# Cluster stage of a decoder kernel: exponential from the scores, the cap one pass later, the sigmoid as a tangent that GpSimd finishes

### Which function is being tuned?

```python
def _L1_xattn_ref(X, C, sim_alpha, sim_beta):
    sim = sigmoid(sim_beta + sim_alpha * einsum('bkd,btd->bkt', C, X))
    max_idx = argmax(sim, axis=1)
    mask = one_hot(max_idx, K, axis=1)
    sim_out = sim * mask
    agg = einsum('bkt,btd->bkd', sim_out, X) + C
    denom = sum(mask, axis=-1, keepdims=True) + 1.0
    out = einsum('bkt,bkd->btd', sim, agg / denom)
    return X + out

x = x + _L1_xattn_ref(layernorm(x), ctx_1024, sim_alpha, sim_beta)
```

### What does the change do?

The exponential is taken from the score bank with the factor and the bias applied by ScalarE, and is scaled by 2^-40 through its bias; the cap becomes a minimum in the pass that adds one (now 2^-40), so that VectorE's multiplying and capping pass is gone. The mask and the column of ones carry the factor 2^-40 and its inverse. The sigmoid is written as 0.5 tanh(x/2) + 0.5: ScalarE takes the tangent, and GpSimd multiplies and adds, in place, ahead of its `own` additions of the same pair.

```diff
--- before.py
+++ after.py
@@ -51,7 +51,8 @@
 EPS = 1e-5
 MAGIC = 1.5 * 2.0 ** 23
 NEG = -1e30
-EXP_CAP = 87.0
+W_CAP = 2.0 ** 126
+ONE = 2.0 ** -40
 QMAX = 2.0 ** 15 - 1
 WMAX = 2.0 ** 3 - 1
 
@@ -264,7 +265,7 @@
     bo0 = sb("bo0", [P, D])
     bo1 = sb("bo1", [P, D])
     sim_ab = sb("sim_ab", [P, 2])
-    sim_neg = sb("sim_neg", [P, 2])
+    sim_neg, sim_half = sb("sim_neg", [P, 2]), sb("sim_half", [P, 2])
     routerT = sb("routerT", [P, DC, E])
     router_b = sb("router_b", [P, E])
     expert_b = sb("expert_b", [P, EO])
@@ -370,7 +371,7 @@
         c_sim = pair("c_sim", [P, TT, S])
         c_out = pair("c_out", [P, TT, D])
         c_least, c_best, c_first, c_den, c_rden = (pair(n, [P, TT]) for n in ("c_least", "c_best", "c_first", "c_den", "c_rden"))
-        c_cap = sb("c_cap", [P, 1], F32, here)
+        c_tanh = [sim[:].rearrange("p a n -> p (a n)") for sim in c_sim]
     with ExitStack() as here:
         wide_hi, wide_lo = (sb(f"wide_{part}", [P, DC, B * S], F32R, here) for part in ("hi", "lo"))
         pooled = sb("pooled", [P, DC, B], F32, here)
@@ -442,7 +443,7 @@
     f_magic3, f_oq, f_down, f_added = (sem(f"f_{n}") for n in ("magic3", "oq", "down", "added"))
     cl = Attention()
     cl.xn, cl.turned, cl.xT, cl.cT = sem("c_xn"), sem("c_turned"), sem("c_xT"), sem("c_cT")
-    cl.by_token, cl.by_cluster, cl.z, cl.e, cl.sim = (sem(f"c_{n}") for n in ("by_token", "by_cluster", "z", "e", "sim"))
+    cl.by_token, cl.by_cluster, cl.tanh, cl.e, cl.sim = (sem(f"c_{n}") for n in ("by_token", "by_cluster", "tanh", "e", "sim"))
     cl.least, cl.best, cl.xm, cl.mask, cl.agg, cl.out = (sem(f"c_{n}") for n in ("least", "best", "xm", "mask", "agg", "out"))
     cl.spread, cl.added, cl.own = sem("c_spread"), sem("c_added"), sem("c_own")
     mo = Attention()
@@ -1001,7 +1002,9 @@
                 first_parts("qk")
                 act.wait_ge(loaded["small"], 16 * N_SMALL)
                 act.activation(bq[:], bq[:], ACT.Copy, scale=SCALE0)
-                act.activation(sim_neg[:], sim_ab[:], ACT.Copy, scale=-1.0)
+                act.activation(sim_neg[:, 0:1], sim_ab[:, 0:1], ACT.Copy, scale=-1.0)
+                act.activation(sim_half[:], sim_ab[:], ACT.Copy, scale=0.5)
+                act.activation(sim_neg[:, 1:2], sim_ab[:, 1:2], ACT.Copy, scale=-1.0, bias=math.log(ONE))
             else:
 
                 for to, frm, by in ((w.q_hi, w.q, SCALE1), (w.k_hi, w.k, 1.0), (a.wv_parts[0], w.v, 1.0)):
@@ -1140,12 +1143,17 @@
 
         def clusters(first, last):
             for u in range(2):
-                act.wait_ge(cl.z, first + u + 1)
-                act.activation(c_w[u][:], c_w[u][:], ACT.Exp, bias=sim_neg[:, 1:2]).then_inc(cl.e, 1)
+                act.wait_ge(cl.by_token, first + u + 1)
+                if positive(first):
+                    act.wait_ge(cl.mask, first + u - 1)
+                act.activation(c_w[u][:].rearrange("p a n -> p (a n)"), bank[4 * u + 1][:], ACT.Exp, bias=sim_neg[:, 1:2],
+                               scale=sim_neg[:, 0:1]).then_inc(cl.e, 1)
             for u in range(2):
                 act.wait_ge(cl.by_cluster, first + u + 1)
-                act.activation(c_sim[u][:].rearrange("p a n -> p (a n)"), bank[4 * u + 2][:], ACT.Sigmoid, bias=sim_ab[:, 1:2],
-                               scale=sim_ab[:, 0:1]).then_inc(cl.sim, 1)
+                if positive(first):
+                    act.wait_ge(cl.spread, first + u - 1)
+                act.activation(c_tanh[u][:], bank[4 * u + 2][:], ACT.Tanh, bias=sim_half[:, 1:2],
+                               scale=sim_half[:, 0:1]).then_inc(cl.tanh, 1)
             for u in range(2):
                 act.wait_ge(cl.best, first + u + 1)
                 for tt in range(TT):
@@ -1564,21 +1572,15 @@
         inverse_std(5)
         for u in range(2):
             normalise(c_xn[u], u).then_inc(cl.xn, 1)
-        dve.tensor_scalar(c_cap[:], sim_neg[:, 1:2], -1.0, EXP_CAP, ALU.mult, ALU.add)
         for u in range(2):
-            dve.memset(c_xm[u][:, :, D:D + 1], 1.0)
+            dve.memset(c_xm[u][:, :, D:D + 1], 1.0 / ONE)
         dve.drain()
 
         def clusters(first, last):
-            for u in range(2):
-
-                dve.wait_ge(cl.by_token, first + u + 1)
-                dve.tensor_scalar(c_w[u][:].rearrange("p a n -> p (a n)"), bank[4 * u + 1][:], sim_neg[:, 0:1], c_cap[:], ALU.mult,
-                                  ALU.min).then_inc(cl.z, 1)
             for u in range(2):
                 w_all = c_w[u][:].rearrange("p a n -> p (a n)")
                 dve.wait_ge(cl.e, first + u + 1)
-                dve.tensor_scalar(w_all, w_all, 1.0, None, ALU.add)
+                dve.tensor_scalar(w_all, w_all, ONE, W_CAP, ALU.add, ALU.min)
                 dve.drain()
                 dve.tensor_reduce(c_least[u][:], c_w[u][:], AX, ALU.min)
                 dve.drain()
@@ -1591,7 +1593,8 @@
                 dve.tensor_reduce(c_first[u][:], c_cand[u][:], AX, ALU.max)
                 dve.drain()
                 for tt in range(TT):
-                    made = dve.tensor_scalar(c_mask[u][:, tt, :], c_cand[u][:, tt, :], c_first[u][:, tt:tt + 1], None, ALU.is_equal)
+                    made = dve.tensor_scalar(c_mask[u][:, tt, :], c_cand[u][:, tt, :], c_first[u][:, tt:tt + 1], ONE, ALU.is_equal,
+                                             ALU.mult)
                 made.then_inc(cl.mask, 1)
             if not last:
                 for u in range(2):
@@ -1837,6 +1840,9 @@
                     pool.wait_ge(cl.by_cluster, n - 1)
                 pool.tensor_copy(c_T[u][:], ctxT[:, :, bass.ds(n * S, S)]).then_inc(cl.cT, 1)
             for u in range(2):
+                wait_apart(cl.tanh, first + u + 1)
+                pool.tensor_scalar(c_tanh[u][:], c_tanh[u][:], 0.5, 0.5, ALU.mult, ALU.add).then_inc(cl.sim, 1)
+            for u in range(2):
                 n = first + u
                 at = x[:, bass.ds(n * TT, TT), :]
                 pool.wait_ge(cl.xn, n + 1)
```

### What does the profiler show before the change?

How to read it: one execution, slowest core, us unless ns; L and a number is a source line. 1 busy time by engine, 2 the same in 40 slices (tenths; PEclk the granted TensorE clock), 3 DMA queues, 4 the chain that set the end, 5 groups by cost and what they waited for, 6 DMA issues and landing times.

```text
span 1289.4 us, 25716 instructions
## 1 busy us (share of the span) xinstructions
PE 1062.1 (82%) x8996; PEld 832.5 (65%) x8996; DVE 902.5 (70%) x2203; ACT 686.1 (53%) x1475; POOL 204.2 (16%) x353
## 2 busy tenths in 40 slices
PE   1899999999997589999869930958999986875997
PEld 1788888888885467777544410846777765654886
DVE  4687778778765478788554689347887876886665
ACT  2586576576565255555553767214555554342443
POOL 1000000000000154444200220003333323220000
PEclk9899999999999699999979975979999997996999
DMA  8000000000003000000000000010000001000000
GB/s 326 1 2 1 0 0 0 0 0 0 0 1 116 0 2 2 2 2 2 2 1 0 0 1 0 0 66 1 2 2 2 2 2 66 1 0 1 17 17 33
DMA packets 6224, 21.57 MB, mean 17 GB/s; under 512 B 1408, under 2 KB 3712, under 8 KB 5120
## 3 DMA queue, kind: packets, MB, share of 16 engines
q1 hardware_dynamic: 6144, 20.48, 4.2%
HBM read 18.38 MB, written 2.10 MB: 16 GB/s over the span
## 4 chain that ended last, share of the span: by engine, by line
PE 54%; DVE 23%; issue 12%; ACT 6%; DVEq 3%; DMA 1%; POOL 0%; SPq 0%; ACTq 0%; POOLq 0%
PE bank L499 22%; PE duo L499 7%; PE duo L688 4%; PE duo L578 4%; DVE peaks L1379 3%; PE duo L815 3%; DVE rowmax L1296 3%; PE bank L624 2%; PE bank L712 2%; ACT hi L1023 2%; PE bank L508 2%; DVE gate L1513 1%; PE bank L603 1%; DVE q L1388 1%; DVE p L1309 1%
## 5 line engine op out<-in xcount | busy, mean ns | idle before, releaser
L1379 DVE TENSOR_REDUCE peaks<-duo 128x4 f32<-128x1024 f32 x128 | 155.9, 1218 | 35.1 <-PE duo L688 35.0
L1016 ACT ACTIVATE pT<-duo 128x1024 f32<-128x1024 f32 x128 | 131.3, 1025 | 86.6 <-PE duo L694 81.1
L993 ACT ACTIVATE p<-duo,rowmax 128x128 f32<-128x128 f32 (+1 forms) x256 | 106.2, 425 | 112.7 <-DVE rowmax L1296 111.8
L1296 DVE TENSOR_REDUCE rowmax<-duo 128x1 f32<-128x128 f32 (+1 forms) x256 | 78.9, 351 | 44.2 <-PE duo L578 43.8
L688 PE MATMUL duo<-hi,q 32*128 32x256 f32 x512 | 81.3, 332 | 26.6 <-DVE peaks L1379 17.4
L1773 POOL TENSOR_SCALAR q_shift<-hi,top_rows 128x256 fp32r<-128x256 f32 x64 | 58.8, 919 | 261.9 <-ACT hi L1023 261.9
L508 PE MATMUL bank<-ident,wide_xn 128*128 128x128 f32 x160 | 31.0, 334 | 74.5 <-DVE wk_lo L1249 27.2
L815 PE MATMUL duo<-downT_w,up 128*128 128x256 f32 x192 | 43.1, 388 | 52.6 <-DVE up L1542 52.6
L688 PEld LDWEIGHTS duo<-hi,q 32*128 32x128 f32 x512 | 51.9, 187 | 47.6 <-issue 22.7
L1023 ACT ACTIVATE hi<-bank 128x512 fp32r<-128x512 f32 x64 | 38.3, 599 | 82.5 <-PE bank L499 82.5
L694 PE MATMUL duo<-q,hi 32*128 32x256 f32 x512 | 79.8, 329 | 1.6 <-DVE q_shift L1397 1.4
(11 more groups left out here) (287 smaller groups left out, 3185.8 us busy)
## 6 DMA issues: line engine op xcount, KB each, us to landing
x<-in_x SPq DMA_DIRECT2D x1, 2048.0 KB, 8.1
ctxT<-in_ctxT SPq DMA_DIRECT2D x1, 2048.0 KB, 8.5
expertT_w<-in_expertT SPq DMA_DIRECT2D x1, 2048.0 KB, 7.8
c_tok<-in_c_tok SPq DMA_DIRECT2D x1, 2048.0 KB, 8.3
out<-y SPq DMA_DIRECT2D x4, 512.0 KB, 2.9
wq<-in_wq SPq DMA_DIRECT2D x1, 1024.0 KB, 10.1
wk<-in_wk SPq DMA_DIRECT2D x1, 1024.0 KB, 12.1
wv<-in_wv SPq DMA_DIRECT2D x1, 1024.0 KB, 14.4
```

What stands on the lines that cost most here:

```text
L993: last = act.activation(a.p[:, h % a.p_ring, col:col + nk], bank[SCORES_IN[h]][:, col:col + nk], ACT.Exp, bias=rowmax[:, h, qt:qt + 1], ac ...
L1016: act.activation(a.pT[:, g % 4, :], duo[1][:], ACT.Exp).then_inc(s.exp, 1)
L1296: last = dve.tensor_reduce(rowmax[:, h, qt:qt + 1], bank[SCORES_IN[h]][:, col:col + nk], AX, ALU.max, negate=True)
L1379: dve.tensor_reduce(a.peaks[:, g // 2 % 2, g % 2 * 2:g % 2 * 2 + 2, :].rearrange("p i q -> p (i q)"), duo[0][:].rearrange("p (q k) -> p q ...
```

### What were the times without the change?

| | us |
|---|---|
| median of 3 runs (range) | 1293.69 (1289.83 to 1295.25) |
| the profiled execution, time | 1291.5 |
| the profiled execution, span | 1289.4 |
| TensorE busy | 1062.1 (82%) |
| VectorE busy | 902.5 (70%) |
| ScalarE busy | 686.1 (53%) |
| GpSimd busy | 204.2 (16%) |

### Did it help?

Change in run time: +0.31%.

The changed kernel took 1296.46 us (median of 20 runs, 1290.07 to 1303.59) against 1292.59 us for the kernel before (20 runs, 1288.27 to 1295.90): ratio 1.0031, with a 95% interval of 1.0015 to 1.0046. It is 3.9 us slower by the medians, and its runs spread over 13.5 us instead of 7.6.

The account below looks back on a forecast made before the run. The prediction took a loop across VectorE and TensorE in the cluster stage's four pairs as the bound. Three passages at 1.6 to 2.9 us, about nothing in the last pair, gave 6.9 us: 1286.8 us, range 1282.3 to 1291.8.

Parts of the forecast that it names:

- VectorE's chain: Cap, add, minimum, candidates, first, mask for both batches of a pair; claimed to end 1.6 to 2 us earlier per pair.
- The table load: ScalarE's load before the second sigmoid, hidden behind the second cluster product; its disappearance counted as 0 to 0.2 us.
- GpSimd's work would end earlier against the loop: GpSimd's work ends 2 to 3 us earlier, so some output passes run alone, worth up to 1 us a pair.
- The sum, three passages from pair to pair: Cluster stage's four pairs give three passages at 1.6 to 2.9 us, claimed as 5 to 9 us, likeliest 6.9.
- About nothing in the last pair: In the last pair GpSimd's work newly stands beside the outputs and eats the 1 us gained there.
- The way in which the time would end on the other side: Additions waiting for tangents delay normalising; each pair ends 1 us later, plus 2 us in the last, about 1299 us.

### Why was the prediction wrong?

The prediction was 1286.8 us, 6.9 us faster; the kernel became 3.9 us slower (1296.46 against 1292.59 us, ratio 1.0031, interval 1.0015 to 1.0046).

**The main cause of the outcome** is the place in which GpSimd's old work now runs. The tangent's finishing pass was put ahead of GpSimd's additions of the normalised rows and of its split of the expert weights, so both now wait until the second cluster product is done. Before, the additions ran beside the end of VectorE's normalising and the split beside its output passes; now both run beside its mask and normalising passes, ahead of the first output (in the last pair beside the mask and the first output itself). With that work put back in its old place, and everything else of the change kept, the kernel took 1283.41 us, ratio 0.9944 (0.9922 to 0.9966). And with nothing but the late place, added to the kernel before as a wait, it took 1296.97 us, ratio 1.0038 (1.0023 to 1.0054). The split is most of it: with the split alone late (and the next pair's copies, which follow it) the ratio was 1.0005, with the additions alone late 0.9957. The loss arrives in two ways: the last pair is longer at the same clock, and in a part of the executions TensorE's clock is lower; both are told below.

Point by point:

- *VectorE's chain, from its first add to the second batch's mask, would end 1.6 to 2 us earlier in each pair.* Right only for its start: from the first scores to the first add it was 2.50 us before and 0.92 us after, 1.6 us. To the end of the second mask it was 9.95 us before and 9.61 us after in the third pair, so 0.3 us were left; with GpSimd's old work back in its place it was 8.53 us in the second pair and 9.28 us in the third. The exponential and the cap alone, without the tangent, gave 0.9964 (0.9948 to 0.9980).
- *The table load is worth 0 to 0.2 us.* Right for the load that I looked at, the sigmoid's, which hid behind the second cluster product. Missed was the other: once the exponential waits for the scores alone, its own load starts only when they are there. With the sigmoid kept, 1.28 us of load stood ahead of the exponential in two of the four pairs, and that kernel took 1286.79 us, 3.4 us above the one with the tangent and GpSimd in its old place, though the two intervals overlap. That the tangent earns its keep by this is likely and not shown beyond noise. The Trainium skill, page "ScalarE: Activation LUTs", section "Table sets: the hidden batching unit", has the exponential and the tangent in one set, so that one load serves both; the trace agrees, with no load between the two in the changed kernel.
- *GpSimd's work would end earlier against the loop, so that output passes run alone, worth up to 1 us a pair.* This is the step that failed. Its first half came true: an output's two passes took 0.62 us instead of 1.54. But work that leaves one place arrives at another, and I counted only where it left. In the third pair the candidates and mask of the second batch took 2.95 instead of 1.48 us and the normalising 4.46 instead of 2.33: 3.6 us more, against 2.05 us less in the outputs (1.24 instead of 3.29). The 3.6 us all stand ahead of the first output, which releases TensorE's spreading product, and only 0.92 of the 2.05 us do. From VectorE's first add to its first output it was 12.3 us before and 14.8 us after, which takes back the 1.6 us of the front and 0.9 us more. The shorter second output then gives something back, as TensorE had waited 0.87 us for it before.
- *The sum, three passages from pair to pair at 1.6 to 2.9 us each.* At full clock the third pair took 21.22 us from its first scores to the next pair's, where it had taken 21.48: 0.3 us gained. In the trace in which the clock fell it took 23.88 us, 2.4 us more than before.
- *About nothing in the last pair.* Too kind. Before, no such GpSimd work stood beside the last outputs, and two output passes took 0.61 us; now they took 2.80 us, and the second mask 2.29 us instead of 0.61, as the lines below show. From the last pair's first scores to the end of the stage it was 17.61 us before and 19.35 us in the second trace of the changed kernel, both at full clock: 1.7 us more, and that with the earlier front already taken off. With GpSimd's old work back in its place it was 16.48 us, at full clock too.
- *The way in which the time would end on the other side*, additions that hold back the normalising until each pair ends 1 us later, with 2 us lost in the last, 1299 us, is close in size and in the last pair. But it named the additions, and with the additions alone late the kernel was faster than before (0.9957); the split did most of the harm. This way was left outside the range, which ended at 1291.8 us, and had no chance of its own (0.04 stood for slower by over 0.5%, which neither 1299 us nor the measured time is). The contention behind it was in the rows that I had quoted: 1.54 us beside GpSimd, 0.62 us alone.

The last pair, from the timeline of the kernel before and then from that of the changed kernel:

```profile
1154.63 0.61 DVE L1594 TENSOR_SCALAR c_mask<-c_cand,c_first 128x256 f32<-128x256 f32 x2
...
1156.36 0.61 DVE L1614 TENSOR_SCALAR c_out<-c_out,c_rden 128x256 f32<-128x256 f32 x2
```

```profile
1154.02 2.53 POOL L1849 TENSOR_TENSOR x<-x,c_xn 128x512 f32 x2
1154.41 2.29 DVE L1596 TENSOR_SCALAR c_mask<-c_cand,c_first 128x256 f32<-128x256 f32 x2
...
1157.81 2.80 DVE L1617 TENSOR_SCALAR c_out<-c_out,c_rden 128x256 f32<-128x256 f32 x2
1157.85 2.35 POOL L1857 TENSOR_TENSOR expert_lo<-expertT_w,expert_hi  x1 [0.25 <-POOL expert_hi L1854]
```

**A second part of the loss is TensorE's clock.** Two traces of the changed kernel have the same VectorE passes to 0.03 us in the middle pairs, and cluster stages of 99.05 and 92.06 us (91.01 before). In the third pair of the first, TensorE was busy for 3.27 of 6.80 us, the granted clock had fallen to 0.50 by the end of that stretch, and the spreading product behind it took 3.78 us; in the second it was busy for 3.07 of 6.60 us, the clock stayed at 1.00 and the product took 1.99 us. The changed kernel's median clock was 0.928 over its first 20 runs and 0.9295 over 12 later ones, that of the kernel before 0.931 to 0.932. Taking only executions with a mean clock of 0.932, the changed kernel took 1292.3 to 1293.7 us (three of them) and the kernel before 1290.1 to 1292.5 us (ten). So of the 3.9 us something like half, an estimate from these runs, goes with the clock, and the rest (1 to 2 us) is there at an equal one, where the traces have it in the last pair. That the kernels with the split late have the lowest median clocks (0.927 to 0.9295, against 0.931 to 0.9335 for the others) fits a lower clock as a consequence of the late place, but is an observation only. Why the clock falls behind such a stretch in one execution and not in the next, these runs do not show.

### What carries over to other kernels?

Before giving an engine a new task, write down what stands behind it in that engine's order, and beside which passes of the others that work will now run: a pass of 0.6 us for each batch, put in front of 6 us of old work, cost more than it saved (0.0087 of the time, 11 us, between the same work in two orders). Contention is to be charged in both places, where it leaves and where it arrives, and it costs most ahead of what the next engine waits for. Look at the last round by itself: at full clock the third pair came out level here and the last one 1.7 us longer. When a function starts to wait directly for its input, look for its table load as well: a load that had time ahead of a later wait can come onto the path.

### What did the runs show of the hardware?

- Some VectorE passes beside a GpSimd instruction take as long as that instruction, as if they waited for its end. The normalising passes of one form, alone 0.4 us each, in the changed kernel (ns, minimum, median and maximum):

```profile
L1207 DVE TENSOR_SCALAR c_xn<-x,moments,rstd x16: 401/694/2480, 1070.0 to 1136.4; 128x256 f32<-128x256 f32 x8, 128x256 f32 x8
```

  The longest, 2480 ns, is as long as the split's second instruction beside it (2.47 us). A reduction over 512 elements beside the additions took 0.69 us, the same as without them. The Trainium skill, page "SBUF — State Buffer", section "Who interferes with whom", says that VectorE's two-port modes and GpSimd share a port pair that whoever comes first holds for its whole instruction, and that a reduction doesn't take it. By that rule only the tensor-scalar passes and those with two inputs from SBUF suffer, and the traces agree: 0.41 to 2.48 us for the one kind, 0.86 to 2.20 us for two candidate passes, 0.69 us throughout for the reduction.
- ScalarE read the scores from the bank, scaled and took the exponential in 0.78 us, where VectorE's multiply and cap of such a tile had taken 0.81 us and the exponential after it 0.72 us: the separate pass of 0.81 us had saved ScalarE 0.06 us.
- Two executions of the same kernel, with the same VectorE passes to 0.03 us in the middle pairs, differed by 7.0 us in one stage of 92 us, at mean granted clocks of 0.86 and 0.94 in it.
